# Causal attention: q and k are split straight from PSUM over 128 partitions, and the layouts for the logits are stacked by eight DMA transfers per pair of heads

## What was changed

The buffer `raw` and the separate step `high` are taken out. ScalarE rounds the projection from PSUM to `hi` on all 128 partitions, and VectorE subtracts `hi` from the PSUM bank to `lo`, also on 128 partitions. Eight transfers per pair, in place of two, put `hi` and `lo` into the layouts that the logits read. TensorE's next projection waits for `lo_ready` in place of `kept`; the slots of VectorE's subtractions move from 2, 4, 8, 9 to 1, 4, 6, 7. `PE_SLOTS` and `ACT_SLOTS` stay.

```diff
     PE_SLOTS = (0, 1, 4, 6, 7, 9, 10, 14)
     ACT_SLOTS = (0, 3, 5, 6, 8, 9)
-    HIGH_SLOTS = (2, 4, 6, 8)
-    DVE_SLOTS = {0: 2, 1: 4, 2: 8, 3: 9, 6: 10, 7: 14}
+    DVE_SLOTS = {0: 1, 1: 4, 2: 6, 3: 7, 6: 10, 7: 14}
+    STACKS = 8
...
-        qs = sb("qs", [P, 2, 2, S], F32R); ks = sb("ks", [P, 2, 2, S], F32R)
-        raw = sb("raw", [P, 2, 512])
+        qks = sb("qks", [P, 2, 2, 2, S], F32R)
         ksw = sb("ksw", [P, 2, 2, S], F32R)
+        hi = sb("hi", [P, 2, S], F32R); lo = sb("lo", [P, 2, S], F32R)
...
-            def swap(u):
+            def stack(u):
                 for h in range(2):
-                    sp.dma_start(ksw[h * D1:(h + 1) * D1, u].bitcast(F32), ks[(1 - h) * D1:(2 - h) * D1, u].bitcast(F32)).then_inc(swapped, 16)
+                    mine, top, low = slice(h * D1, (h + 1) * D1), slice(0, D1), slice(D1, 2 * D1)
+                    sp.dma_start(qks[top, u, :, h, :].bitcast(F32), hi[mine].bitcast(F32)).then_inc(stacked, 16)
+                    sp.dma_start(qks[low, u, :, h, :].bitcast(F32), lo[mine].bitcast(F32)).then_inc(stacked, 16)
+                    sp.dma_start(ksw[top, u, h, :].bitcast(F32), lo[mine, 0].bitcast(F32)).then_inc(stacked, 16)
+                    sp.dma_start(ksw[low, u, h, :].bitcast(F32), hi[mine, 0].bitcast(F32)).then_inc(stacked, 16)
...
             def step(it, u):
-                sp.wait_ge(lo_ready, 4 * it + 6)
-                swap(1 - u)
+                sp.wait_ge(lo_ready, 4 * it + 8)
+                stack(1 - u)
...
                     elif n < 5:
-                        pe.wait_ge(kept, 4 * it + 4 + n)
+                        pe.wait_ge(lo_ready, 4 * it + 4 + n)
...
-                    nc.tensor.matmul(bS[j % 2][:, o:e], qs[:, u, h, q], ks[:, u, h, o:e], start=True, stop=False, skip_group_check=True)
-                    nc.tensor.matmul(bS[j % 2][:, o:e], qs[:, u, h, q], ksw[:, u, h, o:e], start=False, stop=(e < n), skip_group_check=True)
+                    nc.tensor.matmul(bS[j % 2][:, o:e], qks[:, u, 1, h, q], qks[:, u, 0, h, o:e], start=True, stop=False, skip_group_check=True)
+                    nc.tensor.matmul(bS[j % 2][:, o:e], qks[:, u, 1, h, q], ksw[:, u, h, o:e], start=False, stop=(e < n), skip_group_check=True)
...
                     if j == 0:
-                        pe.wait_ge(lo_ready, 4 * it + 4)
-                        pe.wait_ge(swapped, 2 * 16 * (it + 1))
+                        pe.wait_ge(stacked, STACKS * 16 * (it + 1))
...
                 dve.wait_ge(hi_ready, before + 1)
-                for h in range(2):
-                    own, other = slice(h * D1, (h + 1) * D1), slice((1 - h) * D1, (2 - h) * D1)
-                    last = nc.vector.tensor_tensor((ks, qs)[w][other, u, h, cols], raw[own, n % 2, :], (ks, qs)[w][own, u, h, cols].bitcast(F32),
-                                                   ALU.subtract)
-                last.then_inc(lo_ready, 1)
+                nc.vector.tensor_tensor(lo[:, w, cols], bJ[:], hi[:, w, cols].bitcast(F32), ALU.subtract).then_inc(lo_ready, 1)
...
-            def keep_projection(n, before):
-
-                after(act, lo_ready, before - 1)
-                nc.scalar.activation(raw[:, n % 2, :], bJ[:], ACT.Copy).then_inc(kept, 1)
-
-            def high(u, n, before):
+            def high(n, batches):
                 w, c = n // 2, n % 2
-                act.wait_ge(kept, before + 1)
-                for h in range(2):
-                    own = slice(h * D1, (h + 1) * D1)
-                    last = nc.scalar.activation((ks, qs)[w][own, u, h, c * 512:(c + 1) * 512], raw[own, n % 2, :], ACT.Copy)
-                last.then_inc(hi_ready, 1)
+                if n % 4 == 0:
+                    after(act, stacked, STACKS * 16 * batches)
+                nc.scalar.activation(hi[:, w, c * 512:(c + 1) * 512], bJ[:], ACT.Copy).then_inc(hi_ready, 1)
```

More of the change, by code:

```diff
@@ L935, in causal_attention @@
         oT = sb("oT1", [P, 2, S])
-        (staged, proj_done, kept, hi_ready, lo_ready, swapped, v_ready, s_done, smin_ready,
+        (staged, proj_done, hi_ready, lo_ready, stacked, v_ready, s_done, smin_ready,
          exp_done, recip_ready, p_ready, pT_done, pT_act, pT_dve, o_done, o_out, y_done, x_done) = sems(
-            nc, ctx, "staged proj_done kept hi_ready lo_ready swapped v_ready s_done smin_ready "
+            nc, ctx, "staged proj_done hi_ready lo_ready stacked v_ready s_done smin_ready "
             "exp_done recip_ready p_ready pT_done pT_act pT_dve o_done o_out y_done x_done")
@@ L968, in _ @@
         def _(sp):
-            def swap(u):
+            def stack(u):
                 for h in range(2):
-                    sp.dma_start(ksw[h * D1:(h + 1) * D1, u].bitcast(F32), ks[(1 - h) * D1:(2 - h) * D1, u].bitcast(F32)).then_inc(swapped, 16)
-            sp.wait_ge(lo_ready, 2)
-            swap(0)
+                    mine, top, low = slice(h * D1, (h + 1) * D1), slice(0, D1), slice(D1, 2 * D1)
[3 more added lines that the diff above has]
+                    sp.dma_start(ksw[low, u, h, :].bitcast(F32), hi[mine, 0].bitcast(F32)).then_inc(stacked, 16)
+            sp.wait_ge(lo_ready, 4)
+            stack(0)
             def step(it, u):
-                sp.wait_ge(lo_ready, 4 * it + 6)
-                swap(1 - u)
+                sp.wait_ge(lo_ready, 4 * it + 8)
+                stack(1 - u)
             steps(sp, N, step)
-            sp.wait_ge(swapped, 2 * 16 * (N + 1))
+            sp.wait_ge(stacked, STACKS * 16 * (N + 1))
         @block.gpsimd
@@ L1014, in _ @@
                 if 1 <= n <= 4:
-                    pe.wait_ge(kept, n)
+                    pe.wait_ge(lo_ready, n)
                 if n == 5:
@@ L1107, in _, with low @@
         def _(dve):
-            def low(u, n, before):
+            def low(n, before):
                 w, c = n // 2, n % 2
@@ L1112, in low @@
                 dve.wait_ge(hi_ready, before + 1)
-                for h in range(2):
-                    own, other = slice(h * D1, (h + 1) * D1), slice((1 - h) * D1, (2 - h) * D1)
-                    last = nc.vector.tensor_tensor((ks, qs)[w][other, u, h, cols], raw[own, n % 2, :], (ks, qs)[w][own, u, h, cols].bitcast(F32),
-                                                   ALU.subtract)
-                last.then_inc(lo_ready, 1)
+                nc.vector.tensor_tensor(lo[:, w, cols], bJ[:], hi[:, w, cols].bitcast(F32), ALU.subtract).then_inc(lo_ready, 1)
             for n in range(4):
-                low(0, n, n)
+                low(n, n)
             def add_output(it, n):
@@ L1128, in extra @@
                 if n < 4:
-                    low(1 - u, n, 4 * it + 4 + n)
+                    low(n, 4 * it + 4 + n)
                 elif n >= 6 and (not isinstance(it, int) or it > 0):
@@ L1198, in _ @@
                 if n < 4:
-                    keep_projection(n, n)
-                    high(0, n, n)
+                    high(n, 0)
                 else:
@@ L1207, in extra @@
                     if n < 4:
-                        keep_projection(n, 4 * it + 4 + n)
+                        high(n, it + 1)
                     else:
@@ L1235, in slot @@
             def slot(it, u, j):
-                for n in range(4):
-                    if HIGH_SLOTS[n] == j:
-                        high(1 - u, n, 4 * it + 4 + n)
                 for n in range(6):
```

## The computation

```python
q = jnp.einsum('bsd,hqd->bhsq', x, w_q)
k = jnp.einsum('bsd,hqd->bhsq', x, w_k)
v = jnp.einsum('bsd,hvd->bhsv', x, w_v)
scores = jnp.einsum('bhsq,bhtq->bhst', q, k)
masked = jnp.where(causal, -jnp.inf, scores)
weights = jax.nn.softmax(masked / jnp.sqrt(jnp.float32(dq)), axis=-1)
out = jnp.einsum('bhst,bhtv->bhsv', weights, v)
```

## The kernel as it stood

| quantity | before |
|---|---|
| time, median of 3 runs | 2170.76 us (2169.03 to 2171.59) |
| the profiled execution: its span | 2173.5 us |
| TensorE busy (PE) | 1974.4 us, 91% |
| VectorE busy (DVE) | 1730.8 us, 80% |
| ScalarE busy (ACT) | 1335.7 us, 61% |
| DMA moved | 46.35 MB |
| transfers to `ksw` | 66 of 512 KB, 5.4 us to landing |

### Profiler output for the unedited kernel

The page is one execution under the profiler, slowest core; times in us unless marked ns, Lnnn a source line. Parts: engine busy times, 40 slices in busy tenths (PEclk is TensorE's granted clock), DMA queues, the critical chain, the costliest instruction groups (busy, mean ns, idle before and its releaser), DMA issues. The chain is left out here.

```text
span 2173.5 us, 49405 instructions
## 1 busy us (share of the span) xinstructions
PE 1974.4 (91%) x16242; PEld 1540.6 (71%) x16242; DVE 1730.8 (80%) x3866; ACT 1335.7 (61%) x3638; POOL 317.5 (15%) x358
## 2 busy tenths in 40 slices
PE   5878888888779999999999999999999978999999
PEld 3446666666657777777777777777777767888888
DVE  6878888888778989899999999999999956444444
ACT  1116667767468787878787878787878753222222
POOL 2313433443210101010101010101010100000000
PEclk9989999999689999999999999999999999999999
DMA  1000000000111010101010101010101020000000
GB/s 55 1 1 2 1 0 0 0 0 0 39 39 40 21 39 19 39 19 39 19 39 19 39 19 39 19 39 19 39 19 39 19 71 22 6 10 6 5 5 10
DMA packets 19125, 46.35 MB, mean 21 GB/s; under 512 B 2041, under 2 KB 12418, under 8 KB 14850
## 3 DMA queue, kind: packets, MB, share of 16 engines
q1 hardware_dynamic: 19074, 45.70, 8.8%
HBM read 9.00 MB, written 2.10 MB: 5 GB/s over the span
## 5 line engine op out<-in xcount | busy, mean ns | idle before, releaser
L1136 DVE TENSOR_REDUCE smin<-psum 128x1 f32<-128x1024 f32 (+7 forms) x512 | 384.7, 751 | 37.2 <-PE psum L1049 33.1
L1217 ACT ACTIVATE prob_long<-psum,smin 128x1024 f32<-128x1024 f32 (+3 forms) x256 | 244.3, 954 | 180.4 <-DVE smin L1136 178.8
L1047 PE MATMUL psum<-ks,qs 128*128 128x512 f32 (+3 forms) x768 | 296.6, 386 | 19.0 <-ACT prob_long L1217 17.4
L625 ACT ACTIVATE prob<-psum,smin 128x128 f32<-128x128 f32 x512 | 183.2, 385 | 148.0 <-DVE smin L574 148.0
L1369 ACT ACTIVATE sg<-psum 128x512 f32<-128x512 f32 x160 | 95.4, 597 | 269.8 <-PE psum L1322 231.3
L1048 PE MATMUL psum<-ksw,qs 128*128 128x512 f32 (+3 forms) x768 | 256.8, 347 | 0.0
L1378 DVE TENSOR_TENSOR g<-sg,psum 128x512 f32<-128x512 f32 x160 | 109.3, 684 | 180.4 <-ACT sg L1369 179.5
L1058 PE MATMUL psum<-ident,prob_long 128*128 128x128 f32 x1664 | 228.3, 275 | 1.2 <-ACT probT_long L1226 1.2
L1072 PE MATMUL psum<-probT_long,v 128*64 128x256 f32 (+1 forms) x1792 | 193.9, 367 | 0.4 <-ACT probT_long L1226 0.2
L1047 PEld LDWEIGHTS psum<-ks,qs 128*128 128x128 f32 x768 | 145.2, 189 | 59.4 <-ACT prob_long L1217 39.9
L1058 PEld LDWEIGHTS psum<-ident,prob_long 128*128 128x128 f32 x1664 | 177.8, 141 | 12.2 <-issue 10.8
(11 more groups left out here) (201 smaller groups left out, 4438.4 us busy)
## 6 DMA issues: line engine op xcount, KB each, us to landing
ksw<-ks SPq DMA_DIRECT2D x66, 512.0 KB, 5.4
out_x<-x SPq DMA_DIRECT2D x8, 256.0 KB, 2.3
ewraw<-in_w1T SPq DMA_DIRECT2D x4, 256.0 KB, 4.5
ewraw<-in_w3T SPq DMA_DIRECT2D x4, 256.0 KB, 5.0
w2s<-in_w2T SPq DMA_DIRECT2D x2, 512.0 KB, 6.2
x<-in_x SPq DMA_DIRECT2D x1, 512.0 KB, 3.8
we<-in_We SPq DMA_DIRECT2D x1, 512.0 KB
wraw<-in_w_qT SPq DMA_DIRECT2D x1, 512.0 KB, 4.1
```

Source lines behind the costliest of these rows:

```text
L625: last = nc.scalar.activation(prob[:, h, :], bS[g % 2][:, (h % Q4) * P:(h % Q4 + 1) * P], ACT.Exp, bias=smin[:, h:h + 1], scale=-1.0, accu ...
L1047: nc.tensor.matmul(bS[j % 2][:, o:e], qs[:, u, h, q], ks[:, u, h, o:e], start=True, stop=False, skip_group_check=True)
L1136: nc.vector.tensor_reduce(smin[:, j:j + 1], bS[j % 2][:, 0:(qt + 1) * P], AX.X, ALU.min).then_inc(smin_ready, 1)
L1217: nc.scalar.activation(prob[j % 2][:, j % NP // 2, 0:n], bS[j % 2][:, 0:n], ACT.Exp, bias=smin[:, j:j + 1], scale=-1.0, accum_out=sums[:, ...
```

## A guess before measuring

TensorE was taken to bound the loop; 8.4 us of stalls less 0.5 us idle and 0.5 us relief give 7.4 us a pair, 237 us in 32 pairs, plus some 8 us at the start: 2405 us, between 2310 and 2470.

## On the chip

The kernel now needs 14.9% more time.

The changed kernel takes 2495.32 us (median of 4 runs, 2495.19 to 2495.81). The kernel before takes 2171.18 us beside it. The ratio over all runs is 1.1487, with a 95% interval of 1.1468 to 1.1506: 324 us slower, and 25 us above the top of the range.

A forecast was written before the change was run, and what follows sets the result against it.

The forecast's parts named there:

- What bounds the kernel, TensorE in the loop over pairs: In the loop over 32 pairs TensorE sets the pace; a pair takes 34.7 us, at most 1.6 us idle.
- 8.4 us of stalls a pair, in slots 1, 4, 6 and 7: TensorE's projections wait for VectorE's subtraction to free the shared PSUM bank: 2.9, 0.6, 2.2 and 2.7 us.
- 1.0 us a pair to be set against the stalls: In each pair, 0.5 us of idle already there and 0.5 us of relief come off the 8.4 us.
- The failed step: In the loop, 8.4 us of stalls less 0.5 and 0.5 us gave 7.4 us a pair, 237 us in 32 pairs.
- The transfers, some 15 us, just fit; some 8 us more at the start: Before slot 0: 3 MB a pair instead of 1 MB, about 15 us available; the start costs some 8 us more.
- Lighter work for VectorE and ScalarE, 9.6 us a pair, is worth 0.5 us a pair at most: In the loop, about 9.6 us of instructions leave two engines that do not set the pace; gain at most 0.5 us.
- The strongest way to the other side: In the loop VectorE, 4.6 us lighter, subtracts before TensorE wants the bank; idle shrinks, about 2130 us; chance of faster 0.09.

## Review

### Why the prediction was wrong: the stalls were forecast, the clock was not

The main cause of the 324 us: TensorE's next projection shares one PSUM bank with the last, and it now waits until VectorE has subtracted, where before it waited only for ScalarE's copy. Putting the copy back alone took the kernel from 2495.32 to 2229.06 us. Changing only the awaited semaphore, in a variant of the old kernel with moved slots, cost 424.6 us. The cost has two parts, idle time (5.9 us a pair, net) and, behind it, stretches at half the clock, which make TensorE busy 3.7 us a pair longer.

- **What bounds the kernel, TensorE in the loop over pairs: right.** The length of a pair was misread: it is 36.2 us, not 34.7 us. The idle time, 1.66 us a pair where at most 1.6 us were said, was as good as right.
- **8.4 us of stalls a pair, in slots 1, 4, 6 and 7: right.** The waits for the subtraction are 7.7 us a pair. The timeline shows 2.95, 0.25, 2.13 and 1.74 us in these slots, where 2.9, 0.6, 2.2 and 2.7 us were forecast. The last is shorter at least in part because TensorE's seven transposes ahead of it took 1.70 us at the low clock, where eight took 1.04 us at the full one, so part of that stall passed as slow work.
- **1.0 us a pair to be set against the stalls: too little.** All other idle time went, 1.66 us. The net growth of idle time is 5.9 us and not 7.4 us.
- **The failed step: the sum held idle time alone.** It took each product at its duration of before, at full clock. The granted clock in the loop fell from 1.00 to 0.89, and TensorE is busy 3.7 us a pair longer for the same products. With the stalls filled by products that compute nothing new, the clock stayed at 1.00 and the time fell by 97.9 us, to 2397.42 us, 8 us from the forecast of 2405 us. That it came so near is partly luck: a pair grew by 6.5 us there and not by the forecast 7.4 us, and some 20 us came outside the loop. In the changed kernel, too, the clock cost more than the miss shows, since the idle time had been forecast 1.5 us a pair too high. The Trainium skill has this mechanism on the page "TensorE: Matmul & The Clock Gate", section "What's actually happening": the engine's default is the throttled state, activity releases it, and the two states are 1.2 and 2.4 GHz. The trace agrees: 1.00 from 1005 to 1010 us, then 0.63, then 0.50, with idle stretches of 2.1 and 1.7 us in between, and 1.00 again from 1025 us, after TensorE had been busy from 1020 to 1025 us.
- **The transfers, some 15 us, just fit; some 8 us more at the start: right in kind, too small.** They take 17.4 us. At the start TensorE waits 12.5 us for them in one piece. In the loop of the changed kernel TensorE shows no wait for them, as a pair had grown to 45.8 us. In the kernel with the copy put back, at 37.55 us a pair, they cost 2.5 us a pair, and with the four transfers of k issued earlier that wait went and the time became 2128.81 us. On transfers like these, which cover 64 partitions each, the Trainium skill, page "SBUF — State Buffer", section "Door 1: The DMA port swizzle", says that partitions 0 to 63 reach 8 of the 16 ports and gives 196 GB/s measured at 1 MiB. The rate in the trace is close to that: 204 and 213 GB/s from 1020 to 1030 us, with the queues busy throughout. That the ports set this rate is not shown, since no run moved the bytes over 128 partitions.
- **Lighter work for VectorE and ScalarE, 9.6 us a pair, is worth 0.5 us a pair at most: too low.** With the bank freed by the copy and the transfers early, a pair takes 34.58 us, 1.6 us less than before, though ScalarE's copy is back. TensorE's idle time fell from 1.66 to 0.48 us a pair: of its 40.3 us from 720 to 1600 us in the kernel before, 37.6 us were waits for ScalarE, and 7.6 us are left. No run tells the lighter work from the moved slots. In the changed kernel itself the two engines became lighter by 3.3 and 4.4 us a pair, 7.7 us together.
- **The strongest way to the other side, VectorE early enough for every bank: did not come.** VectorE is lighter, by 3.3 us a pair and not by the 4.6 us forecast, but in slot 1 its subtraction stands behind the normalisation of unit 0, which waits for an exponential that ScalarE makes behind its rounding. A lighter load does not move that order: the stall there was 2.95 us.

### What to carry to other kernels

When a buffer's release moves from one engine to another, look up where the new releaser's instruction stands in that engine's order, and what it waits for there. How busy that engine is on average, and how much lighter the change makes it, does not answer this. When stalls come to TensorE, price them twice, as idle time and as slower work behind them at a lower granted clock (here 98 us on top of some 225 us), and ask of every transfer whether it still lands in time once the loop is short again.

### What the runs showed of the hardware that was not expected

Stalls that were none of them longer than 3.0 us brought TensorE's clock to 0.50 (1.2 GHz) for a part of the pair. With the three longer stalls of a pair filled by products it stayed at 1.00 in the loop, although TensorE still waited up to 1.1 us at a time.

VectorE's normalisation can take four times as long beside GpSimd's addition. In the old kernel with its subtractions and roundings moved to earlier slots, the timeline has both:

```profile
997.25 2.37 POOL L774 TENSOR_TENSOR xsb<-xh,xl 128x1024 f32 x1
...
997.54 2.50 DVE L1144 TENSOR_SCALAR prob_long<-prob_long,recip 128x768 f32<-128x768 f32 x1
```

The same form takes 0.62 us elsewhere in that kernel, and here it ends just behind the addition. In the kernel before it was a subtraction that met the addition: those for q take 1.15 us on average from 720 to 1600 us, those for k 0.69 us. Moving the subtractions to earlier slots put a normalisation in its place. In the changed kernel it is the one of 384 columns, with 1.18 us on average where it took 0.42 us before, and at two a pair this takes back 1.5 us of VectorE's saving.
